# Two transformer layers on one core: accumulator banks of the attentions dealt as three single banks for the row maxima and four for the transposed scores

## The edit

The four banks of the two pairs and the three of the ring are dealt anew. Banks 4, 5 and 6 are a ring of single banks for the scores; each maximum now reads one bank of up to 512 columns (one head) and frees it by itself, so there are twice as many maxima, of half the width. Banks 0, 1, 2 and 7 are a ring of four for the transposed scores. The last step's ring has the same five banks in another order. The counts of the semaphores follow.

```diff
-B_RING = 3
+A_BANKS = (4, 5, 6)
+A_RING = len(A_BANKS)
+B_BANKS = (0, 1, 2, 7)
+B_RING = len(B_BANKS)
...
-LAST_RING = (0, 1, 2, 6, 7)
+LAST_RING = (*B_BANKS, A_BANKS[-1])
...
     if i < start:
-        return i % B_RING, i - B_RING
+        return B_BANKS[i % B_RING], i - B_RING
...
-                def pair_maximum(n):
+                def tile_maximum(n, j):
 
                     qt, half, w, _ = turns[n // 2 % len(turns)]
                     it, side = 1 + n // per, n % 2
-                    if n % per == 0 and it > 1:
+                    if n % per == 0 and j == 0 and it > 1:
                         dve.wait_ge(S["mm"], START + it - 1)
-                    dve.wait_ge(S["a_ready"], START + first + n + 1)
-                    dve.reduce_max(mx[:, it % 2, half, 2 * side:2 * side + 2, qt:qt + 1], pair[n % 2][:, :, 0:w], AX)\
+                    u = 2 * n + j
+                    dve.wait_ge(S["a_ready"], START + first + u + 1)
+                    dve.reduce_max(mx[:, it % 2, half, 2 * side + j, qt:qt + 1], banks[A_BANKS[u % A_RING]][:, 0:w], AX)\
                        .then_inc(S["a_used"], 1)
...
                     for k in range(per):
-                        pair_maximum(per * (it - 1) + k)
+                        for j in range(2):
+                            tile_maximum(per * (it - 1) + k, j)
...
-                        if n >= 2:
-                            pe.wait_ge(S["a_used"], START + first + n - 1)
-                    ins = pe.matmul(pair[n % 2][:, j, 0:w], qst[l][st][r:r + SROWS, j, qt * P:(qt + 1) * P],
+                    u = 2 * n + j
+                    if u >= A_RING:
+                        pe.wait_ge(S["a_used"], START + first + u - A_RING + 1)
+                    ins = pe.matmul(banks[A_BANKS[u % A_RING]][:, 0:w], qst[l][st][r:r + SROWS, j, qt * P:(qt + 1) * P],
                                     kst[l][st][r:r + SROWS, j, half * CHUNK:half * CHUNK + w], start=True, stop=not diagonal)
-                    if j and not diagonal:
+                    if not diagonal:
                         ins.then_inc(S["a_ready"], 1)
...
                         for j in range(2):
-                            ins = mask(pair[n % 2][:, j, w - P:w], upb, ROWS * (n % 2))
-                        ins.then_inc(S["a_ready"], 1)
+                            ins = mask(banks[A_BANKS[(2 * n + j) % A_RING]][:, w - P:w], upb, ROWS * (n % 2))
+                            ins.then_inc(S["a_ready"], 1)
```

More of the change, by code:

```diff
@@ L191, in ring_use @@
     if i < start:
-        return i % B_RING, i - B_RING
+        return B_BANKS[i % B_RING], i - B_RING
     k, n = i - start, len(LAST_RING)
     if k < B_RING:
-        return i % B_RING, i - B_RING
+        return B_BANKS[i % B_RING], i - B_RING
     if k < n:
         return LAST_RING[k], None
-    return (i - k + k % n) % B_RING if k % n < B_RING else LAST_RING[k % n], i - n
+    return B_BANKS[(i - k + k % n) % B_RING] if k % n < B_RING else LAST_RING[k % n], i - n
 class Then:
@@ L1158, in attention @@
                 base = before[0]
-                def pair_maximum(n):
+                def tile_maximum(n, j):
                     qt, half, w, _ = turns[n // 2 % len(turns)]
                     it, side = 1 + n // per, n % 2
-                    if n % per == 0 and it > 1:
+                    if n % per == 0 and j == 0 and it > 1:
                         dve.wait_ge(S["mm"], START + it - 1)
-                    dve.wait_ge(S["a_ready"], START + first + n + 1)
-                    dve.reduce_max(mx[:, it % 2, half, 2 * side:2 * side + 2, qt:qt + 1], pair[n % 2][:, :, 0:w], AX)\
+                    u = 2 * n + j
+                    dve.wait_ge(S["a_ready"], START + first + u + 1)
+                    dve.reduce_max(mx[:, it % 2, half, 2 * side + j, qt:qt + 1], banks[A_BANKS[u % A_RING]][:, 0:w], AX)\
                        .then_inc(S["a_used"], 1)
                 def join(it):
-                    dve.wait_ge(S["a_used"], START + first + per * it)
+                    dve.wait_ge(S["a_used"], START + first + 2 * per * it)
                     dve.tensor_tensor(mmx[:, :, :], mx[:, it % 2, 0], mx[:, it % 2, 1], ALU.max).then_inc(S["mm"], 1)
@@ L1529, in ring_free @@
                     if b is None:
-                        pe.wait_ge(S["a_used"], START + first + per * (STEPS - 1))
+                        pe.wait_ge(S["a_used"], START + first + 2 * per * (STEPS - 1))
                     elif b >= 0:
```

## What the kernel has to compute

```python
def _L0_attn_ref(x, attn_qkvw, attn_qkvb, attn_ow, attn_ob):
    ...
    scores = jnp.einsum('bhqd,bhkd->bhqk', q, k) * scale
    probs = jax.nn.softmax(scores, axis=-1)
    ctx = jnp.einsum('bhqk,bhkd->bhqd', probs, v)
    ...
x = L0_attn_x
xn = _layernorm(x, axis=-1)
x = x + _L0_attn_ref(xn, ...) + _L0_ffn_ref(xn, ...)
xn = _layernorm(x, axis=-1)
x = x + _L1_attn_ref(xn, ...) + _L1_ffn_ref(xn, ...)
return x
```

## Where the time went without the edit

| | |
|---|---|
| median of 3 runs | 2113.5 us (2107.72 to 2113.83) |
| profiled execution, its own time | 2120.68 us |
| its span in the trace | 2118.7 us |
| TensorE matmuls busy | 1996.6 us (94%) |
| VectorE busy | 1323.1 us (62%) |
| ScalarE busy | 990.3 us (47%) |
| GpSimd busy | 442.4 us (21%) |
| mean granted clock of TensorE | 0.959 |
| 500 to 700 us (first attention): TensorE, VectorE, ScalarE busy | 200.00, 181.97, 160.98 us |

### Its profile

How to read it: one execution, slowest core, us unless ns; L and a number is a source line. 1 busy time by engine, 2 the same in 40 slices (tenths; PEclk the granted TensorE clock), 3 DMA queues, 4 the chain that set the end, 5 groups by cost and what they waited for, 6 DMA issues and landing times.

```text
span 2118.7 us, 27540 instructions
## 1 busy us (share of the span) xinstructions
PE 1996.6 (94%) x10480; PEld 835.2 (39%) x10480; DVE 1323.1 (62%) x1709; ACT 990.3 (47%) x2041; POOL 442.4 (21%) x720
## 2 busy tenths in 40 slices
PE   5999899999999999999999999989999999999995
PEld 3443434333333333333333444434344444444432
DVE  3764454668999999999981222222447788867611
ACT  1110110107887888788877211101027777767730
POOL 2111111011121112121212201100013444434530
PEclk9989899998999999999999899999979999989998
DMA  5646763463333443344320525341444556556324
GB/s 202 166 126 168 148 165 92 127 142 54 67 50 48 68 69 50 48 89 87 69 68 7 152 89 159 86 132 54 110 76 66 85 87 93 94 100 120 75 67 161
DMA packets 152051, 207.56 MB, mean 98 GB/s; under 512 B 25712, under 2 KB 96368, under 8 KB 149872
## 3 DMA queue, kind: packets, MB, share of 16 engines
q1 hardware_dynamic: 118720, 140.18, 31.1%
q0 software_dynamic: 29696, 60.35, 11.7%
q10 hardware_dynamic: 3504, 5.27, 0.7%
HBM read 131.25 MB, written 73.40 MB: 97 GB/s over the span
## 4 chain that ended last, share of the span: by engine, by line
PE 84%; DVE 6%; DMA 4%; ACT 2%; issue 2%; POOL 0%; SPq 0%; DVEq 0%; ACTq 0%; POOLq 0%
PE pair L1250 24%; PE bank L1574 18%; PE pair L1513 17%; PE bank L1556 10%; PE bank L1250 9%; DVE mx L1167 3%; DMA q_parts<-arena 2%; PE pair L1256 2%; PE pair L1396 1%; DMA res<-arena 1%; PE bank L1265 1%; ACT arena L874 1%; DMA dni<-den 0%; PE pair L1357 0%; DMA arena<-rden 0%
## 5 line engine op out<-in xcount | busy, mean ns | idle before, releaser
L1167 DVE TENSOR_REDUCE mx<-pair 128x2 f32<-128x1024 f32 (+3 forms) x840 | 899.3, 1107 | 153.3 <-PE pair L1513 77.3
L874 ACT ACTIVATE arena<-bank 128x512 f32<-128x512 f32 (+3 forms) x1167 | 580.4, 564 | 215.8 <-PE bank L1556 211.3
L874 ACT ACTIVATE prx<-bank 128x512 f32<-128x512 f32 (+2 forms) x582 | 285.9, 548 | 95.7 <-PE bank L1556 95.1
L1250 PE MATMUL pair<-arena,wqkv 128*128 128x512 f32 x512 | 249.4, 628 | 9.7 <-DVE arena L1099 7.6
L1556 PE MATMUL bank<-qst_first,kst_first 50*128 50x512 f32 (+3 forms) x629 | 243.0, 460 | 3.6 <-ACT prx L874 3.5
L666 POOL DMA_DIRECT2D ctx<-cx x256 | 124.9, 493 | 579.7 <-ACT cx L757 577.9
L1574 PE MATMUL bank<-arena 128*32 128x512 f32 (+3 forms) x1632 | 210.0, 588 | 2.1 <-POOL arena L659 1.6
L1556 PE MATMUL bank<-qst_third,kst_third 50*128 50x512 f32 (+3 forms) x560 | 208.2, 443 | 2.8 <-ACT arena L874 2.1
L1556 PE MATMUL bank<-qst_second,kst_second 50*128 50x512 f32 (+3 forms) x560 | 210.8, 446 | 0.1
L832 ACT ACTIVATE arena<-pair,bqk 128x512 fp32r<-128x512 f32 x64 | 44.0, 687 | 356.3 <-PE pair L1250 309.0
L1513 PE MATMUL pair<-kst_second,qst_second 48*128 48x512 f32 (+3 forms) x560 | 189.9, 450 | 5.5 <-DVE mx L1167 5.2
(11 more groups left out here) (154 smaller groups left out, 2138.9 us busy)
## 6 DMA issues: line engine op xcount, KB each, us to landing
q_parts<-arena SPq DMA_DIRECT2D x32, 512.0 KB, 3.4
k_parts<-arena SPq DMA_DIRECT2D x32, 512.0 KB, 2.8
v_ones<-arena SPq DMA_DIRECT2D x32, 512.0 KB, 3.2
arena<-v_ones SPq DMA_DIRECT2D x22, 512.0 KB, 10.6
qst_first<-q_parts SPq DMA_DIRECT2D x72, 128.0 KB, 4.4
kst_first<-k_parts SPq DMA_DIRECT2D x72, 128.0 KB, 7.4
wo<-code_halves POOLq DMA_DIRECT2D x8, 1024.0 KB, 6.5
prx<-code_halves POOLq DMA_DIRECT2D x8, 1024.0 KB, 5.9
```

Of the source, the lines that this page charges most:

```text
L874: act.activation(o, banks[ring_use(l, score_place(l, 4 * n + k))[0]][:, off:], ACT.Exp, scale=SCALE)\
L1167: dve.reduce_max(mx[:, it % 2, half, 2 * side:2 * side + 2, qt:qt + 1], pair[n % 2][:, :, 0:w], AX)\
L1250: last = pe.matmul(o, a, b, start=start and n == 0, stop=stop and n == len(pairs) - 1)
```

## A guess before measuring

The prediction took VectorE's maxima, through the three-bank loop, to pace the first attention, and VectorE's wait behind the masks to cost the causal one: 2113.5 + 22 + 18, about 2153 us, range 2088 to 2200.

## On the chip

The edit cost 4.9% of the run time.

The changed kernel takes 2212.66 us (median of 4 runs, 2204.40 to 2229.68) against 2112.61 us for the kernel before (median of 4 runs). The ratio is 1.0489, 95% interval 1.0419 to 1.0558: slower by about 100 us. Its profiled execution has a span of 2204.9 us, 86.2 us more than that of the kernel before.

What follows compares the result with a forecast made beforehand.

Steps and rivals of the forecast that it cites:

- Direction: Whole kernel: chances 0.68 slower by over 0.3%, 0.10 within 0.3%, 0.22 faster by over 0.3%.
- The loop of the first attention: First attention: last score product to bank release takes 2.72 us a group, 0.09 more; +22 us over 15 x 16 groups.
- the maximum's price: VectorE: a maximum of 2x512 columns costs 1221 ns, one of 512 costs 691; four are 2.76 us against 2.44.
- The masked groups of the causal attention: Causal attention: one older bank left to read behind the masks; 0.15 us for each of 15 x 8 groups, +18 us.
- The ring of four: First attention: a fourth transposed-score bank removes TensorE's 0.34 us wait for an exponential, leaving only VectorE on the first wait.
- The way to a faster kernel: First attention: maxima back to back at 0.61 us, group about 2.45 us, 43 us back, 2070 us; chance of faster 0.22.

## Looking back

### Why the prediction had the right direction and too small a size

The main cause of the loss is the count of banks left for the maxima. With three single banks each score product waits for the maximum three before it, and TensorE and VectorE end up waiting for each other. Four single banks and a ring of three, with the maxima still single, brought the kernel from 2212.66 to 2120.20 us, a ratio to the kernel before of 0.999 (0.996 to 1.003). With three single banks and the same ring of three it took 2225.26 us.

**Direction: right.** The forecast was 2153 us, in a range of 2088 to 2200, with 0.68 on slower. Measured were 2212.66 us, 100 more than before, where 40 were forecast, and above the range.

**The loop of the first attention: right.** The forecast walked from a group's last score product to the values' products, the next score product, its maximum and the release of its bank, and came to 2.72 us a group, where a group took 2.63. The trace after shows 2.72 (751.34 to 754.06). The term for this attention was 22 us and came out as 13.8, because not every group gained 0.09: in the kernel before some groups of a step already took 2.70 us or more, so the step grew by 1.0 us (42.5 to 43.5), not by 16 x 0.09 = 1.4.

For the maximum's price a row of the kernel before served: 691 ns for 512 columns; 683 were measured. The Trainium skill, "VectorE: DVE Perf Modes", in its section on the TRN2 errata, gives 120 cycles plus one for each element for a read from PSUM at 0.96 GHz; an estimate from it is 658 ns for 512 columns and 1192 ns for 1024. The traces have 25 and 29 ns more (683 and 1221) and agree that a fixed part is paid for each instruction: two halves of 683 ns last longer than one whole of 1221.

**The masked groups of the causal attention: this is the step that failed.** In eight of a step's twelve groups a causal mask is added to the score products before their maxima may read them. The forecast saw that the masks come after both products of a half group and that only one older bank is left to read meanwhile, but gave it a guess of 0.15 us for each of 120 masked groups, 18 us. They lost 0.42 us each (3.35 us in the eight of a step), 50 us in all. The forecast spoke only of VectorE's wait. It left out that TensorE stands too: the second score of the next half group needs a bank that VectorE can't begin to read until the masks are through. In the trace that score starts 0.80 us after the first, where the kernel before needed 0.17. The groups of 256 and 128 columns lose most (0.45 to 0.61 us), although their maxima are the cheapest, since in the kernel before TensorE had no wait for VectorE at this place. The forecast walked through the loop of the first attention link by link, and not through the same loop with the masks put in.

With both loops at their measured sizes, 14 and 50 us, the forecast would have been 2178 us, inside its range. The causal groups without a mask add 4 us, the other stages 4 us and the lower clock 14 us in the profiled execution, which at 2206.82 us was one of the two faster of the four.

That the masks' hand-over is this link was tested. With each mask issued right behind the product of its own bank, and nothing else changed, a causal step fell from 31.52 to 29.42 us and the kernel to 2162.70 us, although the same move costs the kernel before 0.8 us a step.

**The clock: not in the forecast at all.** The causal attention's full-clock steps account for 54 of its 68.5 us. The other 14 are steps in which TensorE was granted 1.2 in place of 2.4 GHz for a while: such a step took 38.55 us at a mean granted clock of 0.73, where one at full clock took 31.52. Over that attention the granted clock was 0.93 before and 0.89 after. In the medians the clock may weigh more: the changed kernel's four runs took 2204.40, 2206.82, 2218.51 and 2229.68 us at mean clocks of 0.949, 0.950, 0.938 and 0.936, where the kernel before had 0.955 to 0.967 in 13 runs. With three single banks and a ring of three the clock of that attention was 0.86 (7 of 15 steps were long, against 5 in the changed kernel and 5 in the kernel before); with four single banks it was 0.95, and with the masks moved also 0.95. So the clock did not follow the waits in order: with the masks moved it was higher than in the kernel before (0.93), though a full-clock step took 29.42 us against 27.90, and the first attention, where TensorE's busy time fell from 637.11 to 586.67 us, kept 0.98. Whether the waits cause the lower clock wasn't isolated, and the cause stays open. The Trainium skill, "TensorE: Matmul & The Clock Gate", in its section on psum-queue depth-cycling, describes TensorE idling briefly between groups of matmuls and the clock going up and down with it; the causal attention of the changed kernel (0.89) would fit, the first one (0.98, with waits in every group) doesn't.

**The ring of four: right that it would not pay.** The forecast said that a fourth bank for the transposed scores removes a wait of 0.34 us and that the loop over the maxima then sets the pace. With that ring put back to three banks, and the maxima still in three single ones, the kernel took 2225.26 us against 2212.66. A step of the first attention grew by 0.24 us, a causal step at full clock by nothing (31.52 and 31.58).

**The way to a faster kernel: it did not come.** It assumed maxima back to back, 2.44 us for four. Four do take 2.48 us, but each time VectorE then stood 0.23 us for a score product. The 2070 us that this way would have given lay outside the forecast's own range of 2088 to 2200.

### What to carry to other kernels

Before you move an accumulator bank from one ring to another, walk the loop through the ring that gets smaller, link by link, and do it again for every variant of the loop body, above all for the one in which a bank is handed over late. A ring's waits are set by how many handed-over banks the reader has left while the writer can't go on; the reader's busy time won't show it (here 24.92 us of a step of 31.52). Where the late hand-over is the problem, issue what completes a bank right behind the product that fills it, or give the ring its bank back. Here, with the same instructions, the first brought 1.049 of the time down to 1.020, and the second to 0.999.

### What the runs showed of the hardware that was not expected

- Splitting a maximum in two cost nearly nothing here when the banks sufficed. With four single banks VectorE was busy 40.33 us of a step of 42.83, against 38.72 of 42.50 with pairs, and the kernel took the same time (0.999). Four maxima of 512 columns in a row take 2.48 us, though each lasts 683 ns: they overlap.
- The place of small products among large ones has a price. Moving the mask's products (64 rows, 128 columns) from behind both banks to behind each bank cost 0.8 us in a step of 27.90 with pairs, with the same products issued, and TensorE's busy time grew from 27.21 to 28.03 us. Why wasn't looked into.
